# Two-layer convolution kernel: last spectra copies ahead of the next gather, and two tile transposes ahead of the first products in place of fillers

## The chip, the cores and the metric

The kernel runs on 1 core of one Trainium2 chip. The metric is the device time of one execution in microseconds (us), the median over the runs of a version. Engines: PE is TensorE (matmuls and transposes), PEld its weight load, DVE is VectorE, ACT is ScalarE, POOL is GpSimd, SP issues most of the DMAs.

## What is computed

The input is x, 16 images of 64 channels of 128 x 128, in f32. Each of two layers normalises x by groups of channels and adds a convolution of it to x:

```
x = x + _L0_conv_ref(_gn(x), conv_w, conv_b, bias)     # 3x3 conv + a truncated-FFT conv
x = x + _L1_conv_ref(_gn(x), weight_re, weight_im)     # tiled transform conv
```

The change lies in layer 1, whose core is

```
tiles = 10 x 10 windows at a stride of 8 (16 x 16 of them per image)
Xre, Xim = transform(tiles)                       # one 100 x 100 matrix over a tile's pixels
Yre = einsum('blixy,oixy->bloxy', Xre, weight_re) - einsum(..., Xim, weight_im)
Yim = einsum(..., Xre, weight_im) + einsum(..., Xim, weight_re)
out = the inner 8 x 8 pixels of inverse_transform(Yre, Yim)
```

## The kernel before

Images follow one another, and each engine has its own list of instructions, written out by hand; they are ordered between engines by semaphores alone. While layer 1 works on image i, pieces of layer 0 of image i+1 (statistics, its DFTs) are put between.

Layer 1 goes in two halves (grp 0 and 1) of 64 tile pairs each. A pair holds two tiles of 100 pixels for 64 channels each on 128 partitions. The stages of a half:

- gather (DVE, L602): one copy writes 8 tile pairs (128 x 800) from the normalised image xn (in u2, printed u) to one of two buffers tb (in s_x, printed s_x). There are 16 gathers per image; gather n waits until the transposes that read the buffer's old contents are done.
- transposes (PE, L1025): 4 tile pairs per fill into one of the banks ps2 and ps3; 16 fills per half, k = 0 to 31 per image. Fill k needs gather k//2 and that ACT has emptied the same bank (t1_done of k-2).
- pixel copies (ACT, L773): the bank to px (in xp), one of two buffers.
- forward transform (PE, L1038): 4 matmuls per fill from px, against the 100 x 100 matrix fwd, into pw0 or pw1 (each two banks, so two fills go into one). It increments px_used.
- spectra copies (DVE, L621, and for the lower half of odd fills ACT, L786): pw to spec (in s_x). There are 8 of these double fills per half; DVE does 4 copies for an even one and 2 for an odd one, and in `spectra` a gather stands in front of the copies of each.
- products (PE, L1057): 50 matmuls in 13 fills of up to 4 against wf, into the four banks wide0 to wide3, which are the same banks as pw0 and pw1. ACT empties each (L801), which increments fq_done. Products of a half wait for all spectra copies of that half.
- transposes back (L1082), split into two f16 parts (ACT L812, DVE L633), inverse transform (L1109), addition to xr (DVE L643).

Between the forward transforms of the first half and its products PE runs six filler matmuls (`keep_busy`, L870, 128x128, into ps3), whose results nobody reads. At the half's boundary DVE computes the statistics of the next image (L501, 16 instructions, then L507), PE averages them over groups with one matmul (`mean`, L864), and DVE goes on with them (L513 to L515); a second `mean` stands at n == 2 of the second half. After the first half's products PE runs `mean`, two fills of transposes (k = 16 and 17), and then the second half's first forward transform, which waits for all 13 product copies of ACT (fq_done) and for the pixel copy of fill 16. A matmul of f32 shows as two records in the trace, a transpose as one.

Of the kernel before, what the change touches and what calls it, by code (L numbers as in the profile page):

```python
# [9 lines left out]
P = 128  # L10
# [6 lines left out]
PX = N_FREQ * N_FREQ  # L17
# [11 lines left out]
T1_FILLS = PAIRS // GRP // 4  # L29
FW_FILLS = T1_FILLS // 2  # L30
# [117 lines left out]
def conv_preact_kernel(nc, x, p_w, q_w, cw, w_mix, conv_b, bias, c_ident, c_ident16, c_gmean, c_fwd,  # L148
# [11 lines left out]
    with ctx:  # L160
# [10 lines left out]
        px = [xp[:, 4 * W * r:4 * W * r + 4 * W] for r in (2, 3)]  # L171
# [6 lines left out]
        tb = [s_x[:, SLOTS * P + 8 * PX * r:SLOTS * P + 8 * PX * (r + 1)] for r in range(2)]  # L178
# [20 lines left out]
        ident, ident16 = sb("ident", [P, P]), sb("ident16", [P, P], f16)  # L199
# [44 lines left out]
        tb_ready = sem("tb_ready")  # L244
# [8 lines left out]

        T1_ALL, FW_ALL, FQ_ALL = GRP * T1_FILLS, GRP * FW_FILLS, GRP * FQ_FILLS
        TB_ALL = T1_ALL // 2
        T2_ALL, IN_ALL = GRP * T2_FILLS, GRP * IN_FILLS
        XH_CHUNKS = C // 4
        XH_BUFS = 12
# [7 lines left out]
        def upto(it, u, per_image, k=0):  # L266


            return it * (U * per_image) + (u * per_image + k)
# [220 lines left out]
        def _(dve):  # L490
# [114 lines left out]
            def spectra(it, u, grp, more):  # L605


                for n in range(FW_FILLS):
                    k = grp * FW_FILLS + n
                    if more and grp and n == 2:  # L610
                        constant_term(it, u + 1)
                    if k + 2 < TB_ALL:
                        gather(it, u, k + 2)
                    dve.wait_ge(px_used, upto(it, u, T1_ALL, 2 * (k + 1)))
                    if n == 0 and grp > 0:
                        dve.wait_ge(fq_full, upto(it, u, FQ_ALL, grp * FQ_FILLS))
                    for h in ((1,) if n % 2 else (0, 1)):
                        src = pw[n % 2][C * h:C * h + C, :, 0:4 * PX].rearrange("p b (t v f) -> p v f b t", v=2, f=SLOTS)
                        for v in range(2):
                            dst = spec[C * v:C * v + C, :, 64 * h + 8 * n:64 * h + 8 * n + 8].rearrange("p f (b t) -> p f b t", b=2)  # L620
                            ins = dve.tensor_copy(dst, src[:, v])  # L621
                    ins.then_inc(fw_odd_upper if n % 2 else fw_even, 1)
                    if more and grp and n == 0:
                        variance(it, u + 1, 0)

# [72 lines left out]
        def _(act):  # L698
# [57 lines left out]
            def coefficients(it, u):  # L756

                for n in range(8):
                    act.wait_ge(ft_full, upto(it, u, 8, n + 1))
                    act.copy(ft[:, :, 8 * n:8 * n + 8],  # L760
                             wide[n % 4].bitcast(f16).rearrange("p (o h) -> p h o", h=H)).then_inc(ft_done, 1)

            def pixels_and_spectra(it, u, grp, more):
                for n in range(T1_FILLS + 1):
                    if more and grp and n == 5:
                        root(it, u + 1, 0)
                    if n < T1_FILLS:
                        k = grp * T1_FILLS + n
                        act.wait_ge(t1_full, upto(it, u, T1_ALL, k + 1))
                        if k >= 2:  # L770

                            act.wait_ge(px_used, upto(it, u, T1_ALL, k - 1))
                        act.copy(px[n % 2][0:PX, :], ps[2 + n % 2][0:PX, :]).then_inc(t1_done, 1)  # L773

                    if n < 4:
                        continue
                    m = (n // 4) * 2 - 1
                    k = grp * FW_FILLS + m
                    if n % 4 == 0:
                        act.wait_ge(px_used, upto(it, u, T1_ALL, 2 * (k + 1)))  # L780
                        if m == 1 and grp > 0:
                            act.wait_ge(fq_full, upto(it, u, FQ_ALL, grp * FQ_FILLS))
                    for v in (range(2) if n == T1_FILLS else range(n % 4, n % 4 + 1) if n % 4 < 2 else ()):
                        src = pw[1][0:C, :, 0:4 * PX].rearrange("p b (t v f) -> p v f b t", v=2, f=SLOTS)
                        dst = spec[C * v:C * v + C, :, 8 * m:8 * m + 8].rearrange("p f (b t) -> p f b t", b=2)
                        ins = act.copy(dst, src[:, v])  # L786
                        if v == 1:
                            ins.then_inc(fw_odd_lower, 1)
# [28 lines left out]
            def image(it, u, more):  # L817
                if more:

                    rows_dft(it, u + 1)  # L820
                root(it, u, 1)
                normalised(it, u)
                if more:
                    spectrum(it, u + 1)
                pixels_and_spectra(it, u, 0, more)
                products(it, u, 0)
                pixels_and_spectra(it, u, 1, more)
                if more:
                    spectrum_normalised(it, u + 1)
                transposed(it, u, 0, more)  # L830
                products(it, u, 1)
                transposed(it, u, 1, more)
                if more:
                    high_parts(it, u + 1)
                    coefficients(it, u + 1)
# [24 lines left out]
        def _(pe):  # L860
# [6 lines left out]
            def keep_busy(count, bank):  # L867

                for _ in range(count):
                    pe.matmul(bank[:, 0:P], ident[:, :], ident[:, :], start=True, stop=True)  # L870
# [81 lines left out]
            def convolve(it, u, more):  # L952
# [56 lines left out]
                if more:  # L1009
                    rows_dft_transposed(it, u + 1, range(3, 4))  # L1010
                    keep_busy(6, wide[1])

            def pixels_and_spectra(it, u, grp, more):

                for n in range(T1_FILLS + 1):
                    if more and grp and n == 2:
                        mean(it, u + 1, 0, 1)
                    if n < T1_FILLS:
                        k = grp * T1_FILLS + n
                        if k >= 2:  # L1020
                            pe.wait_ge(t1_done, upto(it, u, T1_ALL, k - 1))
                        pe.wait_ge(tb_ready, upto(it, u, TB_ALL, k // 2 + 1))
                        for j in range(4):
                            tile = tb[(k // 2) % 2][:, PX * (4 * (k % 2) + j):PX * (4 * (k % 2) + j) + PX]
                            ins = pe.transpose(ps[2 + n % 2][0:PX, P * j:P * j + P], tile, ident[:, :])  # L1025
                        ins.then_inc(t1_full, 1)
                    if n >= 1:
                        m = n - 1
                        k = grp * FW_FILLS + m // 2
                        if m % 2 == 0 and k >= 2:  # L1030

                            for done in ((fw_odd_upper, fw_odd_lower) if k % 2 else (fw_even,)):
                                pe.wait_ge(done, upto(it, u, FW_ALL // 2, k // 2))
                        if m == 0 and grp == 1:
                            pe.wait_ge(fq_done, upto(it, u, FQ_ALL, FQ_FILLS))
                        pe.wait_ge(t1_done, upto(it, u, T1_ALL, grp * T1_FILLS + m + 1))
                        for j in range(4):
                            ins = pe.matmul(pw[(m // 2) % 2][:, m % 2, PX * j:PX * j + PX],  # L1038
                                            px[m % 2][0:PX, P * j:P * j + P], fwd[0:PX, :], start=True, stop=True)
                        ins.then_inc(px_used, 1)  # L1040

            def products(it, u, grp, more, inverses=False):


                if grp == 0:
                    keep_busy(6, ps[3])
                for done in (fw_even, fw_odd_upper, fw_odd_lower):
                    pe.wait_ge(done, upto(it, u, FW_ALL // 2, (grp + 1) * FW_FILLS // 2))
                for n in range(FQ_FILLS):
                    k = grp * FQ_FILLS + n  # L1050
                    if n >= 4:
                        pe.wait_ge(fq_done, upto(it, u, FQ_ALL, k - 3))
                    if n == 3 and inverses and more:

                        pe.wait_ge(z_done, upto(it, u + 1, 1, 1))
                    for j in range(min(4, SLOTS - 4 * n)):
                        ins = pe.matmul(wide[n % 4][:, P * j:P * j + P], spec[:, 4 * n + j, :], wf[:, 4 * n + j, :],  # L1057
                                        start=True, stop=True)
                    ins.then_inc(fq_full, 1)
                    if inverses and n >= FQ_FILLS - IN_FILLS - 1:  # L1060
                        m = n - (FQ_FILLS - IN_FILLS - 1)
                        if m == 0:
                            qt_written(it, u, 0)
                        if m < IN_FILLS:
                            inverse(it, u, 0, m)
# [141 lines left out]
```

## Time and profile before

| | us |
|---|---|
| median of 3 runs | 2569.69 |
| lowest and highest of them | 2559.27 and 2576.85 |
| the profiled execution | 2587.95 |
| its span | 2586.2 |

| engine | busy, us | share of the span |
|---|---|---|
| PE | 2413.6 | 93% |
| PEld | 1959.3 | 76% |
| DVE | 1812.4 | 70% |
| ACT | 1262.4 | 49% |
| POOL | 718.0 | 28% |

Mean granted clock of TensorE: 0.968 of full speed. The profile's page gives averages over the span; where PE waits, and for whom, is read from the timeline of single stretches.

### The profile page before, as it was taken

To read this page: it belongs to the slowest core of one execution; us is meant where nothing else is said; L and a number is where in the kernel's file an instruction comes from. 1 tells how busy PE (TensorE), PEld (TensorE's weight loads), DVE (VectorE), ACT (ScalarE), POOL (GpSimd) and SP (SyncE) were. 2 spreads that over 40 slices of the span, in tenths; PEclk is the share of its full clock that TensorE was granted. 3 is DMA by queue.
4 is the path that set the end of the run, shared out by engine and by line. 5 is a ranking of instruction groups with operands and counts; after the bars stand their busy time and mean duration, and the time that the engine had idled before them with its cause. 6 is when DMAs were issued, how large, how long until landed. Compare 5 with 4: busy or idle time off the path is not lost.

```text
span 2586.2 us, 65632 instructions
## 1 busy us (share of the span) xinstructions
PE 2413.6 (93%) x27876; PEld 1959.3 (76%) x27876; DVE 1812.4 (70%) x3219; ACT 1262.4 (49%) x2194; POOL 718.0 (28%) x984
## 2 busy tenths in 40 slices
PE   1799999999999999999999999999999999999987
PEld 1488695978869688695977869688695978869686
DVE  2377676777758677576777768677776876758755
ACT  1256354554636446364554636456354654636444
POOL 3515123141420415113151330415123141420410
PEclk8799999999999999999999999999999999999989
DMA  9504517063450714518063360714427062360402
GB/s 262 177 13 125 138 52 211 14 185 65 112 151 18 207 40 115 148 35 218 12 176 87 86 177 14 220 30 135 128 58 205 14 184 66 107 156 14 119 1 66
DMA packets 221702, 280.79 MB, mean 109 GB/s; under 512 B 15588, under 2 KB 212708, under 8 KB 212964
## 3 DMA queue, kind: packets, MB, share of 16 engines
q1 hardware_dynamic: 219680, 275.05, 39.5%
q8 instruction: 222, 3.64, 0.6%
q10 hardware_dynamic: 1732, 1.54, 0.2%
q14 instruction: 68, 0.56, 0.1%
HBM read 209.42 MB, written 67.11 MB: 107 GB/s over the span
## 4 chain that ended last, share of the span: by engine, by line
PE 78%; DVE 13%; issue 3%; ACT 3%; SPq 2%; POOL 0%; DMA 0%; DVEq 0%; POOLq 0%; ACTq 0%
PE pw L1057 14%; PE pw L1038 14%; PE ps L964 9%; PE ps L1109 7%; PE ps L1025 7%; DVE u L633 6%; PE ps L970 5%; PE ps L1082 4%; DVE s_x L621 4%; PE ps L980 3%; PE pw L883 3%; PE pw L948 2%; PE pw L904 2%; PE pw L920 2%; PE pw L870 1%
## 5 line engine op out<-in xcount | busy, mean ns | idle before, releaser
L420 POOL TENSOR_TENSOR pairs<-s_x 128x504 f32<-128x504 f32 (+1 forms) x272 | 278.1, 1023 | 1045.4 <-DMA s_x<-in_x_dram 835.8
L1038 PE MATMUL pw<-fwd,xp 100*128 100x100 f32 x4096 | 544.7, 278 | 11.3 <-DVE s_x L621 5.5
L1038 PEld LDWEIGHTS pw<-fwd,xp 100*128 100x128 f32 x4096 | 510.4, 196 | 22.8 <-DVE s_x L621 9.5
L621 DVE COPY s_x<-pw 64x400 f32<-64x400 f32 x768 | 439.9, 573 | 124.7 <-PE pw L1038 115.9
L773 ACT COPY xp<-ps 100x512 f32<-100x512 f32 x512 | 297.7, 585 | 286.5 <-PE ps L1025 285.5
L1057 PE MATMUL pw<-wf,s_x 128*128 128x128 f32 x3200 | 394.9, 279 | 8.6 <-issue 8.6
L1057 PEld LDWEIGHTS pw<-wf,s_x 128*128 128x128 f32 x3200 | 371.1, 192 | 12.0 <-issue 11.2
L801 ACT COPY u<-pw 128x512 f32<-128x512 f32 (+1 forms) x416 | 235.2, 569 | 281.3 <-PE pw L1057 281.3
L633 DVE TENSOR_TENSOR u<-ps,u 100x512 f16<-100x512 f32 x512 | 313.3, 682 | 47.3 <-ACT u L812 44.5
L1025 PE MATMUL ps<-ident,s_x 128*100 128x128 f32 x2048 | 321.5, 284 | 15.0 <-DVE s_x L602 14.7
L501 DVE BATCH_NORM_STATS2 st<-xr 128x6 f32<-128x512 f32 x512 | 318.3, 682 | 22.7 <-DMA xr<-in_x_dram 17.9
L572 DVE TENSOR_TENSOR xr<-ps,xr 128x512 f32<-128x512 f32 x256 | 164.7, 685 | 235.9 <-PE ps L980 235.9
L1082 PE MATMUL ps<-ident,u 128*100 128x128 f32 x2048 | 278.5, 278 | 12.9 <-ACT u L801 7.4
L812 ACT CAST u<-ps 100x512 f16<-100x512 f32 x512 | 278.9, 594 | 14.0 <-PE ps L1082 11.7
L1082 PEld LDWEIGHTS ps<-ident,u 128*100 128x100 f32 x2048 | 214.4, 128 | 88.3 <-DVE u L633 63.1
L1025 PEld LDWEIGHTS ps<-ident,s_x 128*100 128x100 f32 x2048 | 248.6, 141 | 19.2 <-issue 17.5
L964 PE MATMUL ps<-s_x,ws 128*64 128x512 f32 x1024 | 245.4, 597 | 0.7 <-DVE xr L572 0.7
L643 DVE TENSOR_TENSOR xr<-ps,xr 128x512 f32<-128x512 f32 x256 | 172.6, 689 | 102.7 <-PE ps L1109 101.4
L708 ACT COPY u<-pw 128x512 f32<-128x512 f32 x64 | 37.5, 586 | 402.6 <-PE pw L883 402.6
L1109 PE MATMUL ps<-inv,u 100*128 100x64 f16 x6144 | 210.8, 194 | 15.2 <-DVE u L633 11.9
L1109 PEld LDWEIGHTS ps<-inv,u 100*128 100x128 f16 x6144 | 203.4, 99 | 25.0 <-DVE u L633 18.1
L602 DVE COPY s_x<-u 128x800 f32<-128x800 f32 x256 | 171.7, 676 | 65.5 <-POOL u L452 29.1
(83 smaller groups left out, 2389.5 us busy)
## 6 DMA issues: line engine op xcount, KB each, us to landing
xr<-in_x_dram SPq DMA_DIRECT2D x64, 1024.0 KB, 16.5
out_dram<-xr SPq DMA_DIRECT2D x64, 1024.0 KB, 10.3
s_x<-in_x_dram SPq DMA_DIRECT2D x496, 128.0 KB, 3.0
xp<-in_x_dram SPq DMA_DIRECT2D x128, 256.0 KB, 5.2
u<-in_x_dram SPq DMA_DIRECT2D x128, 256.0 KB, 5.0
wf<-in_p_w_dram SPq DMA_DIRECT2D x1, 3200.0 KB, 11.6
xr<-in_q_w_dram SPq DMA_DIRECT2D x1, 3200.0 KB, 18.7
s_x<-in_x_dram SPq DMA_DIRECT2D x16, 96.0 KB, 2.5
```

The lines of the kernel that those rows point to most:

```text
L420: pool.tensor_tensor(two[:, :, 1:W - 1], dst[:, :, 0:W - 2], dst[:, :, 2:W], ALU.add).then_inc(pool_step, 1)
L501: return dve.bn_stats(st[:, m, :], x1[:, 4 * m:4 * m + 4, :].rearrange("p r w -> p (r w)"))
L621: ins = dve.tensor_copy(dst, src[:, v])
L633: dve.tensor_tensor(low, ps[(n + 2) % 4][0:PX, :].rearrange("p (o h t) -> p t h o", o=4, h=2), high, ALU.subtract).then_inc(t2_low, 1)
L773: act.copy(px[n % 2][0:PX, :], ps[2 + n % 2][0:PX, :]).then_inc(t1_done, 1)
L812: act.copy(qt[0][0:PX, :, :, 4 * n:4 * n + 4], ps[(n + 2) % 4][0:PX, :].rearrange("p (o h t) -> p t h o", o=4, h=2)).then_inc(t2_high, 1)
L964: pe.matmul(banks[par][C * h:C * h + C, :], ws[:, C * par:C * par + C], s[:, r:r + 4, :].rearrange("p r w -> p (r w)"), start=True, stop=F ...
L1025: ins = pe.transpose(ps[2 + n % 2][0:PX, P * j:P * j + P], tile, ident[:, :])
L1038: ins = pe.matmul(pw[(m // 2) % 2][:, m % 2, PX * j:PX * j + PX], px[m % 2][0:PX, P * j:P * j + P], fwd[0:PX, :], start=True, stop=True)
L1057: ins = pe.matmul(wide[n % 4][:, P * j:P * j + P], spec[:, 4 * n + j, :], wf[:, 4 * n + j, :], start=True, stop=True)
L1082: ins = pe.transpose(ps[(n + 2) % 4][0:PX, P * j:P * j + P], yt[:, 4 * n + j, :], ident[:, :])
L1109: ins = pe.matmul(ps[n % banks][:, KEPT * j:KEPT * j + KEPT], qt[v][0:PX, t, :, :].rearrange("p h o -> p (h o)"), inv[0:PX, KEPT * w:KEPT ...
```

## The change

1. DVE: in the first half, at the last of the eight double fills (k = 7), the gather (of tiles for the second half, gather 9) stands behind the two spectra copies instead of in front of them.
2. PE: the transposes of fills 16 and 17 stand behind the first half's last forward transform, ahead of the fillers; the second half begins with the forward transform of fill 16. The fillers are two instead of six and go to bank ps0.
3. ACT: the pixel copies of fills 16 and 17 stand behind the first half's last spectra copies, ahead of the product copies.

The core of the diff:

```diff
+        T1_AHEAD = 2
...
-                    if k + 2 < TB_ALL:
+                    if k + 2 < TB_ALL and k != FW_FILLS - 1:
                         gather(it, u, k + 2)
                     dve.wait_ge(px_used, upto(it, u, T1_ALL, 2 * (k + 1)))
...
                     ins.then_inc(fw_odd_upper if n % 2 else fw_even, 1)
+                    if k == FW_FILLS - 1:
+                        gather(it, u, k + 2)
...
+            def pixels(it, u, k):
+                act.wait_ge(t1_full, upto(it, u, T1_ALL, k + 1))
+                if k >= 2:
+                    act.wait_ge(px_used, upto(it, u, T1_ALL, k - 1))
+                act.copy(px[k % 2][0:PX, :], ps[2 + k % 2][0:PX, :]).then_inc(t1_done, 1)
...
-                    if n < T1_FILLS:
...
+                    if grp * T1_AHEAD <= n < T1_FILLS:
+                        pixels(it, u, grp * T1_FILLS + n)
...
                 pixels_and_spectra(it, u, 0, more)
+                for n in range(T1_AHEAD):
+                    pixels(it, u, T1_FILLS + n)
                 products(it, u, 0)
...
+            def tiles(it, u, k):
+
+                if k >= 2:
+                    pe.wait_ge(t1_done, upto(it, u, T1_ALL, k - 1))
+                pe.wait_ge(tb_ready, upto(it, u, TB_ALL, k // 2 + 1))
+                for j in range(4):
+                    tile = tb[(k // 2) % 2][:, PX * (4 * (k % 2) + j):PX * (4 * (k % 2) + j) + PX]
+                    ins = pe.transpose(ps[2 + k % 2][0:PX, P * j:P * j + P], tile, ident[:, :])
+                ins.then_inc(t1_full, 1)
...
-                    if n < T1_FILLS:
...
+                    if grp * T1_AHEAD <= n < T1_FILLS:
+                        tiles(it, u, grp * T1_FILLS + n)
...
                 if grp == 0:
-                    keep_busy(6, ps[3])
+                    for n in range(T1_AHEAD):
+                        tiles(it, u, T1_FILLS + n)
+                    keep_busy(2, ps[0])
```

On PE, around the first half's products (L1025 of before is L1027 after, L1038 is L1048, L870 is L877, L1057 is L1069, L864 is L871). Before:

```order
L1038 MATMUL pw<-fwd,xp 128x100 x8
L870 MATMUL ps<-ident 128x128 x6
L1057 MATMUL pw<-wf,s_x 128x128 x50
L864 MATMUL ps<-sm,gmean 128x1
L1025 MATMUL ps<-ident,s_x 100x128 x8
L1038 MATMUL pw<-fwd,xp 128x100 x4
```

After:

```order
L1048 MATMUL pw<-fwd,xp 128x100 x8
L1027 MATMUL ps<-ident,s_x 100x128 x8
L877 MATMUL ps<-ident 128x128 x2
L1069 MATMUL pw<-wf,s_x 128x128 x50
L871 MATMUL ps<-sm,gmean 128x1
L1048 MATMUL pw<-fwd,xp 128x100 x4
```

The eight transposes moved from behind the products and the mean to in front of the fillers, and four fillers are gone.

On DVE, at the end of the first half (the gather is L602 before and L603 after, the spectra copies L621 and L622). Before:

```order
L621 COPY s_x<-pw 64x50x8 x4
L602 COPY s_x<-u 128x800
L621 COPY s_x<-pw 64x50x8 x2
L501 BN_STATS st<-xr 128x6 x16
L283 COPY carry<-carry 128x1
L507 BN_AGGR sm<-st 128x2
```

After:

```order
L622 COPY s_x<-pw 64x50x8 x6
L603 COPY s_x<-u 128x800
L502 BN_STATS st<-xr 128x6 x16
L284 COPY carry<-carry 128x1
L508 BN_AGGR sm<-st 128x2
```

The gather stands behind the last two copies of the half, directly in front of the statistics.

## Rows read from the trace of the kernel before

**Rows 1.** The page, the chain that ended last: shares by engine, by line.
```profile
PE 78%; DVE 13%; issue 3%; ACT 3%; SPq 2%; POOL 0%; DMA 0%; DVEq 0%; POOLq 0%; ACTq 0%
```
**Rows 2.** Waits of PE (engine, tile, line, releaser: us in total, times, longest).
```profile
PE pw L1057 <- issue: 8.6, 16, 0.5
...
PE pw L1038 <- ACT xp L773: 5.5, 17, 0.3
```
**Rows 3.** Timeline of PE around the products (start us, us, what, idle before).
```profile
1255.51 1.97 PE L1038 MATMUL pw<-fwd,xp 100*128 100x100 f32 x16
1257.32 1.53 PE L870 MATMUL ps<-ident 128*128 128x128 f32 x12
1259.39 11.40 PE L1057 MATMUL pw<-wf,s_x 128*128 128x128 f32 x100 [0.54 <-issue]
1270.62 0.28 PE L864 MATMUL ps<-sm,gmean 128*128 128x1 f32 x2
1270.77 1.06 PE L1025 MATMUL ps<-ident,s_x 128*100 128x128 f32 x8
1272.16 1.11 PE L1038 MATMUL pw<-fwd,xp 100*128 100x100 f32 x8 [0.33 <-ACT xp L773]
1273.10 0.30 PE L864 MATMUL ps<-sm,gmean 128*128 128x1 f32 x2
```
**Rows 4.** Timeline of DVE in the same stretch.
```profile
1255.27 2.33 DVE L621 COPY s_x<-pw 64x400 f32<-64x400 f32 x4 [0.61 <-PE pw L1038]
1257.63 0.58 DVE L602 COPY s_x<-u 128x800 f32<-128x800 f32 x1
1258.13 1.16 DVE L621 COPY s_x<-pw 64x400 f32<-64x400 f32 x2
1259.32 9.59 DVE L501 BATCH_NORM_STATS2 st<-xr 128x6 f32<-128x512 f32 x16
...
1269.02 0.58 DVE L507 BATCH_NORM_AGGREGATE sm<-st 128x2 f32<-128x96 f32 x1
...
1274.79 2.33 DVE L621 COPY s_x<-pw 64x400 f32<-64x400 f32 x4 [2.35 <-PE pw L1038]
```
**Rows 5.** Timeline of ACT in the same stretch.
```profile
1257.52 0.98 ACT L786 COPY s_x<-pw 64x400 f32<-64x400 f32 x2 [1.23 <-PE pw L1038]
1260.55 0.59 ACT L801 COPY u<-pw 128x512 f32<-128x512 f32 x1 [2.05 <-PE pw L1057]
...
1270.38 0.86 ACT L801 COPY u<-pw 128x512 f32<-128x512 f32 x2 [0.31 <-PE pw L1057]
1271.43 1.07 ACT L773 COPY xp<-ps 100x512 f32<-100x512 f32 x2 [0.19 <-PE ps L1025]
```
**Rows 6.** Timeline of PE behind the second half's products.
```profile
1323.80 0.69 PE L1057 MATMUL pw<-wf,s_x 128*128 128x128 f32 x4
1324.95 1.30 PE L1082 MATMUL ps<-ident,u 128*100 128x128 f32 x10 [0.46 <-ACT u L801]
```
**Rows 7.** Timeline of PE, products of images 1 and 16, and of three between.
```profile
167.51 11.40 PE L1057 MATMUL pw<-wf,s_x 128*128 128x128 f32 x100 [0.54 <-issue]
...
1106.70 11.40 PE L1057 MATMUL pw<-wf,s_x 128*128 128x128 f32 x100 [0.54 <-issue]
...
1412.97 11.40 PE L1057 MATMUL pw<-wf,s_x 128*128 128x128 f32 x100 [0.54 <-issue]
...
2494.83 11.40 PE L1057 MATMUL pw<-wf,s_x 128*128 128x128 f32 x100 [0.54 <-issue]
```
**Rows 8.** Stretches: us, busy (x) of PE, PEld, DVE, ACT, POOL; clock; DMA share, GB/s.
```profile
1231.50:1235.00 3.50, 3.11 (x28) 2.95 (x28) 2.83 (x10) 1.92 (x4) 0.56 (x1) 1.00 0.06 14
1385.40:1388.80 3.40, 3.40 (x18) 3.12 (x17) 1.58 (x4) 1.99 (x4) 1.87 (x3) 0.51 0.00 0
760.80:771.00 10.20, 9.82 (x47) 9.50 (x47) 4.86 (x8) 2.92 (x7) 8.65 (x11) 0.50 0.00 0
1325.00:1334.20 9.20, 9.11 (x68) 6.43 (x68) 7.95 (x14) 8.45 (x15) 8.37 (x11) 1.00 0.93 274
```
**Rows 9.** Timeline of PE, the same six records with and without full clock.
```profile
1233.69 0.92 PE L870 MATMUL pw<-ident 128*128 128x128 f32 x6
...
1385.49 1.63 PE L870 MATMUL pw<-ident 128*128 128x128 f32 x6
```

More of the change, by code:

```diff
@@ L766, in pixels_and_spectra @@
                         root(it, u + 1, 0)
-                    if n < T1_FILLS:
[L768 to L773, printed above, removed]
+                    if grp * T1_AHEAD <= n < T1_FILLS:
+                        pixels(it, u, grp * T1_FILLS + n)
                     if n < 4:
@@ L1017, in pixels_and_spectra @@
                         mean(it, u + 1, 0, 1)
-                    if n < T1_FILLS:
[L1019 to L1026, printed above, removed]
+                    if grp * T1_AHEAD <= n < T1_FILLS:
+                        tiles(it, u, grp * T1_FILLS + n)
                     if n >= 1:
```

## The prediction

> **What bounds the kernel now.** I began with the page's chain of work that ended last: PE holds 78% of it and DVE 13% [rows 1]. So a change is worth what it takes out of PE's line. The view of waits then tells where PE stands idle in every image, and two of its entries lie at the boundary that the change touches: the products L1057 wait 16 times, 8.6 us in total, and the forward transform L1038 waits 17 times for ACT's pixel copy L773, 5.5 us in total [rows 2]. All 16 images have the first. For the reasons I read one image's boundary on the timelines of PE, DVE and ACT [rows 3 to 5].
>
> First gap. PE's last forward transform ends at 1255.51 + 1.97 = 1257.48, twelve filler records follow until 1257.32 + 1.53 = 1258.85, and the products begin at 1259.39 [rows 3]. The page puts the 0.54 us to "issue", but the products wait for the half's last spectra copies: on DVE these end at 1258.13 + 1.16 = 1259.29, 0.10 before the products start [rows 4]. ACT's share of these copies ends earlier, at 1257.52 + 0.98 = 1258.50 [rows 5]. In front of DVE's copies stands the gather, 1257.63 for 0.58 us, although the data of the copies were ready at 1257.48. So the gather is on PE's path.
>
> Second gap. The products end at 1259.39 + 11.40 = 1270.79, the next forward transform starts at 1272.16, 1.37 later [rows 3]. In that time PE runs the mean and eight transposes (1.06 us), and waits 0.33 us for the first pixel copy, which ACT starts at 1271.43 behind the last product copies, which end at 1270.38 + 0.86 = 1271.24 [rows 3, 5]. Fills 16 and 17 need nothing of the products; they stand late.
>
> **The change part by part.** (a) DVE, gather behind the copies. The four copies before end at 1255.27 + 2.33 = 1257.60, so the last two start at about 1257.63 in the gather's place and end at 1257.63 + 1.16 = 1258.79 [rows 4]. With the 0.10 us of above the products may start at 1258.89 to 1258.90: 0.49 us earlier. The gather then runs from 1258.79 to about 1259.37, and the statistics L501 start at 1259.3 to 1259.4, as now, since DVE has the same work in another order. Who waits for the gather: fills 18 and 19, which PE reaches at 1272 or later. It is hidden by the whole of the products, at no cost.
>
> (b) PE, eight transposes and four filler records in place of twelve filler records. The trace shows twelve fillers in 1.53 us and eight transposes in 1.06 us [rows 3]; starts of one to the next are thus about 0.11 us for either kind, and 8 + 4 = 12 records again. PE is done at about 1258.8 as now, 0.1 before DVE lets it go. Could it be later? The transposes wait for t1_done of fills 14 and 15, which ACT has given before the last forward transforms could run, and for gather 8, which lies two gathers back. Even at 1.06 + 0.5 us with nothing overlapped PE ends at 1257.32 + 1.56 = 1258.88. So the bound from DVE stands: the first gap gives 0.49. From below: if a fill's start costs PE 0.1 to 0.2 more, it gives 0.3. From above: with DVE's wake-up gone no more than 0.54.
>
> (c) ACT, two pixel copies (1.07 us) before the product copies. They start at 1258.50 behind the spectra copies and end at 1259.57 [rows 5]. The first product copy starts now at 1260.55, 1.16 after the products' start, so at 1260.06 then: ACT is free 0.5 us before. No cost.
>
> (d) Behind the products. PE runs the mean and then the forward transform of fill 16, whose pixels have long been copied. It must still wait for all 13 product copies, as it writes into their banks. ACT ends them at 1271.24, 0.45 behind the end of the products [rows 3, 5]. What PE does after such a wait stands in the trace at the second half: products end at 1323.80 + 0.69 = 1324.49, the next PE work starts at 1324.95 after a wait of 0.46 for the last L801 [rows 6]. From the other side, the wake-up of L1038 by L773 now: the first of the two copies ends about 1271.43 + 0.58 = 1272.01, PE starts at 1272.16, which is 0.15 where the rows 6 have 0.05. So the gap of 1.37 becomes 0.46 to 0.60, and gives 0.77 to 0.91. I take 0.84, the middle, as both ends are the same kind of wait.
>
> (e) The mean and the statistics. The mean needs L507, which ends at 1269.02 + 0.58 = 1269.60 [rows 4]; PE comes to it at 1270.62 now [rows 3] and at 1270.13 then, with 0.5 us left. If that cover were gone, every 0.1 us of lateness would be 0.1 us per image. The second mean stands behind the first forward transform, at 1273.10 now [rows 3], 1271.8 then; DVE's steps between need under 1 us after the first mean, so it doesn't wait.
>
> (f) Does the second half take up what comes earlier? DVE waits 2.35 us for the forward transform before its first copies, at 1274.79 [rows 4], so it follows PE. The next gather waits for fills 16 and 17, which are earlier. DMA requests of the next image and POOL's box sums are released by PE's own progress and move with it.
>
> **Sum.** 0.49 + 0.84 = 1.33 us per image, 16 images: 21.3 us. On the profiled execution that is 2587.95 - 21.3 = 2566.7, 0.82%. That execution lies 18 us above the median of the runs shown, so I take the same 21.3 us from the median: 2569.7 - 21.3 = 2548.4. The bounds of the parts give (0.3 + 0.77) x 16 = 17 us to (0.54 + 0.91) x 16 = 23 us.
>
> **What the clock adds.** The products start at 167.51 in image 1 and 2494.83 in image 16 [rows 7], 155.15 us per image on average, but from 1106.70 to 1259.39 it is 152.69 and to 1412.97 it is 153.58 [rows 3, 7]. One cause is the granted clock near the start of the first half: 1.00 in one image, 0.51 in a stretch of 3.4 us in the next, 0.50 over 10.2 us in another [rows 8]. Six records take 0.92 us at the one and 1.63 us at the other [rows 9]. How much of it an image gets varies, also between executions: 2559 to 2588 us. The change doesn't touch that place, but moves it in time. So I can't say the sign; an image more or less by a 3.4 us stretch is worth up to 3.4 / 2 = 1.7 us, and in 6 of 16 images about 10 us.
>
> Of transposes the Trainium skill says something that speaks against (b), in "TensorE: Matmul & The Clock Gate", part 4 on PE-mode transposes: they don't count as activity for the clock in the way matmuls do. By that rule eight transposes where matmuls were could drop the clock ahead of the products. The trace has a harder case: the 64 transposes L1082 from 1325.0 to 1334.2, with the clock at 1.00 throughout [rows 8]. The measurement decides; I keep the case as a rival.
>
> **Rivals.**
> 1. Forecast: both gaps shrink as worked out, clock losses about as before: 2548 (2541 to 2558). Chance 0.57.
> 2. Both shrink, and the half-clock stretches become fewer as well, by some 6 us or more: 2533 to 2543. For it: one image shows none at all. Chance 0.22.
> 3. Only the first gap goes. Something else holds the forward transform to nearly where it is, such as the wait for the product copies: 0.49 x 16 = 8 us, 2562. Against it: ACT's copies end at a time that I can read. Also here: more half-clock stretches take back about 13 us. Chance 0.16.
> 4. Slower. Low clock directly behind the moved transposes: at half clock the products, 11.40 us, would take about 22.8, 11.4 x 16 = 182 us more and 2731 in all. It decides from 1.33 us per image on: a stretch of 3.4 us at half clock within the products, 1.7 us x 16 = 27, gives 2576, and from 2.9 us per image on it is slower by over 1%. Against it: the clock is 1.00 in all that follows transposes now. Chance 0.03.
> 5. No change in effect, because the copies aren't what the products wait for and ACT holds the second gap: 2570. Against it: the 0.10 us of above. Chance 0.02.
>
> **Numbers.** The range 2534 to 2564 takes in cases 1 and most of 2 and 3. A difference under 1%, 25.7 us, is about what a measurement of this kernel can't tell from none. The sum is 21.3, so case 1 falls within 1%, but for some of its edge; of case 2 most goes beyond. Faster by over 1%: 0.30; within 1%: 0.67; slower: 0.03.
>
> **What would show it.** In the profile after: products start 0.10 us behind DVE's last spectra copies, 1.57 us instead of 2.07 behind the start of the transposes; the next forward transform starts 11.9 us instead of 12.77 behind the products' start, with its wait now put to ACT L801; ACT's first product copy doesn't move against the products. I am wrong if the mean waits for L507, if the clock in the products is below 1.00, or if the gain comes back as DVE waits later in the second half.

## The result and the profile after

| | before | after |
|---|---|---|
| median of 20 runs, us | 2574.19 | 2557.92 |
| lowest to highest, us | 2559.27 to 2582.21 | 2547.02 to 2570.50 |
| span of the profiled execution, us | 2586.2 | 2560.9 |

Ratio after to before: 0.9931, 95% interval 0.9915 to 0.9946. That is 18 us less (14 to 22), 0.7%, within 1%. The time before is here taken over 20 runs; the median of three, from which the prediction started, was 4.5 us lower.

The waits of PE in the changed kernel (line, releaser: us in total, times, longest), where the two waits of [rows 2] stood:

```profile
PE pw L1048 <- issue: 7.0, 16, 0.5
...
PE pw L1048 <- ACT xp L771: 0.5, 2, 0.2
```

The products (L1069) have left the list. The forward transform waits for the pixel copy L771 twice instead of 17 times, and 16 times for something that the view calls "issue". The timeline of PE at the boundary of one image, against [rows 3]:

```profile
1238.29 1.97 PE L1048 MATMUL pw<-fwd,xp 100*128 100x100 f32 x16
1240.10 1.04 PE L1027 MATMUL ps<-ident,s_x 128*100 128x128 f32 x8
1240.97 0.61 PE L877 MATMUL ps<-ident 128*128 128x128 f32 x4
1241.68 11.40 PE L1069 MATMUL pw<-wf,s_x 128*128 128x128 f32 x100
1252.92 0.28 PE L871 MATMUL ps<-sm,gmean 128*128 128x1 f32 x2
1253.63 1.11 PE L1048 MATMUL pw<-fwd,xp 100*128 100x100 f32 x8 [0.43 <-issue]
```

The same stretch of DVE, against [rows 4]:

```profile
1238.05 3.53 DVE L622 COPY s_x<-pw 64x400 f32<-64x400 f32 x6 [0.61 <-PE pw L1048]
1241.61 0.58 DVE L603 COPY s_x<-u 128x800 f32<-128x800 f32 x1
1242.10 9.59 DVE L502 BATCH_NORM_STATS2 st<-xr 128x6 f32<-128x512 f32 x16
...
1251.79 0.58 DVE L508 BATCH_NORM_AGGREGATE sm<-st 128x2 f32<-128x96 f32 x1
...
1256.27 2.33 DVE L622 COPY s_x<-pw 64x400 f32<-64x400 f32 x4 [2.02 <-PE pw L1048]
```

And of ACT, against [rows 5]:

```profile
1240.30 0.98 ACT L791 COPY s_x<-pw 64x400 f32<-64x400 f32 x2 [1.22 <-PE pw L1048]
1241.30 1.07 ACT L771 COPY xp<-ps 100x512 f32<-100x512 f32 x2
1242.85 0.59 ACT L806 COPY u<-pw 128x512 f32<-128x512 f32 x1 [0.47 <-PE pw L1069]
...
1252.67 0.86 ACT L806 COPY u<-pw 128x512 f32<-128x512 f32 x2 [0.31 <-PE pw L1069]
```

What to see: the spectra copies end at 1238.05 + 3.53 = 1241.58, the products start 0.10 later, 1.42 us behind the end of the last forward transform (1240.26); before it was 1.91 (1259.39 - 1257.48). That is 0.49 us. From the products' start to the next forward transform it is 11.95 us instead of 12.77: 0.82 us. ACT's last product copy ends at 1253.53, 0.10 before the forward transform starts, so I read "issue" here as the wait for that copy; the run e7_banks below tests it. All 16 images show both numbers within 0.02 us, except that in the last image the second was 12.60 before (no mean stands there). The boundary gives 1.31 us per image, 21 us in all (20.8 with the smaller gain of the last image). The whole gives 16 by the medians and 18 by the ratio, with the 21 inside the interval of 14 to 22. The experiments ask whether the whole really holds the 21.

### The profile page after: what moved, and what is told of

It reads as the page before. It is cut to its first block, busy times and chain, and to the rows that moved or that the text cites. A ratio compares the mean times of both kernels' runs of the same rounds, so it can differ in the third digit from the quotient of the medians.

```text
span 2560.9 us, 65376 instructions
## 1 busy us (share of the span) xinstructions
PE 2395.4 (94%) x27748; PEld 1942.5 (76%) x27748; DVE 1812.0 (71%) x3219; ACT 1263.3 (49%) x2194; POOL 720.1 (28%) x984
## 3 DMA queue, kind: packets, MB, share of 16 engines
q10 hardware_dynamic: 1732, 1.54, 0.2%
## 4 chain that ended last, share of the span: by engine, by line
PE 75%; DVE 16%; issue 3%; ACT 2%; SPq 2%; POOL 0%; DMA 0%; DVEq 0%; POOLq 0%; ACTq 0%
PE pw L1069 15%; PE pw L1048 13%; PE ps L971 9%; PE ps L1121 7%; DVE u L636 6%; PE ps L1027 6%; DVE s_x L622 6%; PE ps L977 5%; PE ps L1094 4%; PE ps L987 3%; PE pw L890 3%; PE pw L955 2%; PE pw L911 2%; PE pw L927 2%; DVE s_x L603 1%
## 5 line engine op out<-in xcount | busy, mean ns | idle before, releaser
L1048 PE MATMUL pw<-fwd,xp 100*128 100x100 f32 x4096 | 548.1, 279 | 13.4 <-issue 7.0
L622 DVE COPY s_x<-pw 64x400 f32<-64x400 f32 x768 | 440.2, 573 | 131.8 <-PE pw L1048 122.6
L1048 PEld LDWEIGHTS pw<-fwd,xp 100*128 100x128 f32 x4096 | 513.8, 197 | 22.7 <-DVE s_x L622 10.1
L771 ACT COPY xp<-ps 100x512 f32<-100x512 f32 x512 | 298.1, 586 | 293.1 <-PE ps L1027 291.7
L1069 PE MATMUL pw<-wf,s_x 128*128 128x128 f32 x3200 | 394.9, 279 | 1.6
L1069 PEld LDWEIGHTS pw<-wf,s_x 128*128 128x128 f32 x3200 | 371.1, 192 | 4.9 <-issue 4.1
L806 ACT COPY u<-pw 128x512 f32<-128x512 f32 (+1 forms) x416 | 235.5, 570 | 255.6 <-PE pw L1069 255.6
L1027 PE MATMUL ps<-ident,s_x 128*100 128x128 f32 x2048 | 322.8, 285 | 16.1 <-DVE s_x L603 15.6
L1027 PEld LDWEIGHTS ps<-ident,s_x 128*100 128x100 f32 x2048 | 248.5, 140 | 21.6 <-issue 19.9
L603 DVE COPY s_x<-u 128x800 f32<-128x800 f32 x256 | 173.1, 682 | 45.4 <-POOL u L453 36.5
```

The lines of the kernel that those rows point to most:

```text
L771: act.copy(px[k % 2][0:PX, :], ps[2 + k % 2][0:PX, :]).then_inc(t1_done, 1)
L1027: ins = pe.transpose(ps[2 + k % 2][0:PX, P * j:P * j + P], tile, ident[:, :])
```

## Experiments

Each was compared with executions of the kernel before on the same chip. "Local" numbers are two distances on PE's timeline: from the end of the last forward transform to the products, and from the products' start to the next forward transform. Before: 1.91 and 12.77. After: 1.42 and 11.95. The chip was not the same for all of them, so a comparison of two experiments with each other is looser than their ratios to before: on three chips the median of before was 2575.6, 2578.2 and 2581.1 us.

### The DVE part alone

```diff
+                    if k + 2 < TB_ALL and k != FW_FILLS - 1:
...
+                    if k == FW_FILLS - 1:
+                        gather(it, u, k + 2)
```

> The kernel before with the DVE part alone: gather 9 behind the last two spectra copies of the first half; PE and ACT as before. My theory: the products start 0.49 us earlier behind the last forward transform (1.42 us behind its end instead of 1.91), the next forward transform stays 12.77 us behind the products' start, 7.8 us in all (ratio about 0.997). Rival: the products wait for something else than these copies, and nothing moves (1.91 us, ratio 1.000).

```profile
1243.78 1.10 PE L1040 MATMUL pw<-fwd,xp 100*128 100x100 f32 x8
1244.72 1.53 PE L872 MATMUL ps<-ident 128*128 128x128 f32 x12
1246.30 11.40 PE L1059 MATMUL pw<-wf,s_x 128*128 128x128 f32 x100
...
1259.07 1.11 PE L1040 MATMUL pw<-fwd,xp 100*128 100x100 f32 x8 [0.33 <-ACT xp L775]
```

Local: 1.42 and 12.77, as my theory had it. Moving this one copy moved the products, so they did wait for the spectra copies. Whole: 2575.3 us, ratio 1.0005 (0.9979 to 1.0031). The local gain is there in every image, but the whole shows none of its 7.8 us (a ratio of 0.997, which lies outside the interval). Its runs had a mean granted clock of 0.9690, those of before on the same chip 0.9712; what this costs is worked out below.

### The PE and ACT part alone

```diff
# the changed kernel, with in spectra:
-                    if k + 2 < TB_ALL and k != FW_FILLS - 1:
+                    if k + 2 < TB_ALL:
...
-                    if k == FW_FILLS - 1:
-                        gather(it, u, k + 2)
```

> The changed kernel with the gather back in front of the copies: only PE's eight transposes and ACT's two pixel copies are moved, and the fillers are two. My theory: products 1.91 us behind the last forward transform as before, next forward transform 11.95 us behind the products' start instead of 12.77, 0.82 us per image, 13.1 us in all (ratio about 0.995). Rival, that the two parts need each other (the gather late in DVE keeps the early transposes back): less than 0.4 us per image.

The timeline of PE:

```profile
1246.13 1.04 PE L1025 MATMUL ps<-ident,s_x 128*100 128x128 f32 x8
1247.00 0.61 PE L875 MATMUL ps<-ident 128*128 128x128 f32 x4
1248.20 11.40 PE L1067 MATMUL pw<-wf,s_x 128*128 128x128 f32 x100 [0.58 <-DVE s_x L622]
1259.43 0.28 PE L869 MATMUL ps<-sm,gmean 128*128 128x1 f32 x2
1260.15 1.10 PE L1046 MATMUL pw<-fwd,xp 100*128 100x100 f32 x8 [0.43 <-issue]
```

Local: 1.91 and 11.95. Here the wait in front of the products is put to DVE's copies by name. Whole: 2566.2 us, ratio 0.9965 (0.9935 to 0.9994), 9 us, where 13.1 was expected; the interval, 2 to 17 us, holds both. The two parts are independent locally: 0.49 and 0.82.

### Fillers added and taken away

```diff
-                    keep_busy(2, ps[0])
+                    keep_busy(8, ps[0])      # the next: 14; the third: the line is gone
```

> The changed kernel with six filler matmuls more (eight instead of two, twelve records more), so that PE reaches the products later than DVE's copies are done: from the row of twelve fillers and the 0.54 us of slack they start about 1.0 us later per image, 16 to 17 us in all. Theory A, times add up: the time comes back to that of the kernel before within 5 us (ratio 0.999 to 1.001). Theory B, the granted clock takes part of what PE gains or gives part of what it loses, since the same work falls at another time: the time differs from the sum by over 5 us, and the sum of half-clock stretches differs from that of the kernel before by over twice as much.

```profile
1237.73 1.77 PE L1048 MATMUL pw<-fwd,xp 100*128 100x100 f32 x14
...
1240.22 1.95 PE L877 MATMUL ps<-ident 128*128 128x128 f32 x16
1242.01 11.33 PE L1069 MATMUL pw<-wf,s_x 128*128 128x128 f32 x100
...
1253.89 1.11 PE L1048 MATMUL pw<-fwd,xp 100*128 100x100 f32 x8 [0.43 <-issue]
```

Local: 2.50 and 11.88 (the products themselves take 11.33 us here instead of 11.40), so 1.01 us per image or 16 us more than the changed kernel. Whole: 2573.5 us, ratio 0.9997 (0.9968 to 1.0027), 15.5 above the changed kernel's 2557.9 and the time of before, as theory A has it.

> The changed kernel with 12 filler matmuls more (14 instead of two, 24 records more). The run with six more put the products at 2.50 us behind the last forward transform instead of 1.42, so twelve more should put them at 3.8 us: 2.35 us per image less a little, 37 us in all against the changed kernel. Theory A, times add up: ratio to before about 1.006 (2557.9 + 37 = 2595 against 2575 to 2580). Theory B, the granted clock gives back or takes what PE's work gains or loses, also in the sum over many executions: differs from this by over 8 us.

```profile
1244.83 1.88 PE L1048 MATMUL pw<-fwd,xp 100*128 100x100 f32 x15
...
1250.55 11.33 PE L1069 MATMUL pw<-wf,s_x 128*128 128x128 f32 x100
...
1262.43 1.11 PE L1048 MATMUL pw<-fwd,xp 100*128 100x100 f32 x8 [0.43 <-issue]
```

Local: 3.84 and 11.88, 2.35 us per image, 37.6 us more than the changed kernel. Whole: 2595.2 us, ratio 1.0071 (1.0041 to 1.0100); 2557.9 + 37.6 = 2595.5. Within an interval of some 8 us to either side, PE's work in this place counts in full.

> The changed kernel without the two fillers: eight transposes, then PE idles until DVE's copies are done. My theory, what bounds the products are DVE's copies: they start 1.42 us behind the end of the last forward transform, as with the fillers, and the whole is as the changed kernel (ratio to before 0.992 to 0.996). Rival, from the Trainium skill's page TensorE: Matmul & The Clock Gate, part 4 (transposes don't count as activity for the clock as matmuls do): with nothing but transposes and idle time ahead of them the products show a granted clock below 1.00 and take more than 11.40 us in some images; one such stretch of half clock costs up to 1.7 us per image, so ratio 1.000 or above.

```profile
1243.07 1.04 PE L1027 MATMUL ps<-ident,s_x 128*100 128x128 f32 x8
1244.65 11.40 PE L1068 MATMUL pw<-wf,s_x 128*128 128x128 f32 x100 [0.54 <-DVE s_x L622]
```

And the stretch of the products (us, busy of PE, PEld, DVE, ACT, POOL; granted clock):

```profile
1244.65:1256.00 11.35, 11.35 (x102) 11.35 (x102) 10.66 (x19) 7.51 (x14) 0.00 (x0) 1.00 0.01 1
```

Local: 1.42 and 11.95, the same as with two fillers, with 0.54 us of idle time in their place; the products take 11.40 us at full clock. Whole: 2564.5 us, ratio 0.9950 (0.9922 to 0.9978), in the band that I gave, and with the interval overlapping that of the change. At the boundary the two fillers left are hidden: without them neither local number moves. Whether they help the clock elsewhere is open. The mean clock over these runs was the lowest of all (0.9684), but with the banks rotated (below) it was 0.9708 with the fillers and without. Transposes and idle time alone ahead of the products did not bring the clock down here, so the Trainium skill's rule on transposes ("TensorE: Matmul & The Clock Gate", part 4) does not decide this place.

### Where the rest is: the granted clock

The local numbers repeat to 0.02 us, the whole scatters by 20 us and more. The single executions carry their mean granted clock; over the runs of the five experiments so far, of the change, and of before on the same chips (131 executions, one level per kernel and a common slope) the time falls by 2.2 us for each 0.001 of mean clock. At one and the same clock of 0.970 this line gives 2579 for before, 2574 for the DVE part alone, 2567 for the PE and ACT part alone, 2559 for the change (the same without fillers) and 2596 for twelve fillers more: differences of -5, -12, -20 and +17, against local sums of -7.8, -13.1, -21.0 and +16.6 (six fillers more: 2576, so -3 against -4.8). Such a difference is uncertain by 2 to 3 us. By this slope the lower clock of the runs with the DVE part alone, 0.9690 against 0.9712, costs some 5 us, and this is most of what its whole lacked. For the change itself the clock explains little: 0.9701 over 20 runs, against 0.9710 over 64 of before. That would be 2 us by the slope, but single executions lie anywhere from 0.965 to 0.980, so this difference is not clear of noise, and no loss to the clock is shown.

One place where the clock falls comes back in nearly every image: the end of the column DFT of the next image (L911 after), at the start of the first half. That DFT is 16 matmuls that move 32 columns each, the last ten of them in the first line below. In the profiled executions the clock fell there at 14 of the 15 DFTs that stand between images before, and at 13 of 15 after. In the changed kernel one image has:

```profile
1365.61 2.40 PE L911 MATMUL pw<-dft,u 128*128 128x32 f32 x20
1367.84 1.08 PE L877 MATMUL pw<-ident 128*128 128x128 f32 x6
1369.14 1.92 PE L1027 MATMUL ps<-ident,s_x 128*100 128x128 f32 x8 [0.21 <-DVE s_x L603]
```

and as a stretch, with the clock of 0.50 in it:

```profile
1368.60:1378.70 10.10, 9.89 (x47) 9.30 (x47) 4.75 (x8) 2.96 (x6) 8.67 (x11) 0.50 0.00 0
```

The suspected cause is these narrow matmuls, and two experiments took it away. The first exchanges the operands of those 16 matmuls:

```diff
-                    ins = pe.matmul(wide[0][:, 32 * kx:32 * kx + 32], b_t[:, 2 * kx:2 * kx + 2, :].rearrange("p k c -> p (k c)"),
-                                    dft[:, :], start=True, stop=True)
+                    r, col = 32 * (kx // 4), P * (kx % 4)
+                    ins = pe.matmul(wide[0][r:r + 32, col:col + P], dft[:, :],
+                                    b_t[:, 2 * kx:2 * kx + 2, :].rearrange("p k c -> p (k c)"), start=True, stop=True)
```

> The changed kernel, where the 16 matmuls of the next image's column DFT, just ahead of the place where the clock falls in nearly every image, have their operands exchanged: 128 columns move instead of 32, the count stays 16. What follows gets these numbers in another layout, so layer 0 of images 2 to 16 is computed from wrong spectra; the work is otherwise the same. Theory A, the half-clock stretches at the start of the first half come from PE's thin work there: they become rarer, the mean granted clock rises from 0.970 to 0.98 or above, and as the runs so far show 2.2 us for each 0.001 of clock, the time falls by 20 us or more against the changed kernel (ratio to before below 0.986). Theory B, they come from elsewhere: clock and time as in the changed kernel within 5 us.

Whole: 2529.8 us, ratio 0.9812 (0.9773 to 0.9850), mean clock over its runs 0.986. A stretch of the same length, from the end of the DFT on, is at full clock:

```profile
1349.30:1359.40 10.10, 8.80 (x78) 8.39 (x77) 7.13 (x14) 6.12 (x12) 7.85 (x12) 1.00 0.00 0
```

In 10.1 us it holds 78 matmul records where the changed kernel's stretch holds 47. None of the 15 DFTs between images has the fall of the clock behind it any more. Theory A stands. The exchange also makes the weight load short (the last twenty records take 1.54 us instead of 2.40), so the next ones keep the operands and move the 32 columns four times over.

### The same comparison with a quiet clock

```diff
-                    ins = pe.matmul(wide[0][:, 32 * kx:32 * kx + 32], b_t[:, 2 * kx:2 * kx + 2, :].rearrange("p k c -> p (k c)"),
-                                    dft[:, :], start=True, stop=True)
+                    col = P * (kx % 4)
+                    ins = pe.matmul(wide[kx // 4][:, col:col + P].rearrange("p (r n) -> p r n", r=4),
+                                    b_t[:, 2 * kx:2 * kx + 2, :].rearrange("p k c -> p (k c)"),
+                                    dft[:, :].unsqueeze(1).to_broadcast([P, 4, 2 * TRUNC]), start=True, stop=True)
...
-                act.copy(u_t, wide[0].rearrange("p (kx q n) -> p q kx n", q=4, n=8)).then_inc(uu_out, 1)
+                for b in range(4):
+                    src = wide[b].rearrange("p (kx r q n) -> p r q kx n", kx=4, r=4, q=4)
+                    ins = act.copy(u_t[:, :, 4 * b:4 * b + 4, :], src[:, 0])
+                ins.then_inc(uu_out, 1)
...
-                keep_busy(3, wide[1])
+                keep_busy(3, ps[3])
```

> The kernel before, and each of the 16 matmuls of the next image's column DFT moves its 32 columns four times over (128 columns), into four banks instead of one; ACT takes the first quarter of each with four copies instead of one. The result is the same. If the half-clock stretches at the start of the first half come from the thin columns there, and not from the exchange of operands of e9_columns_wide, they go here too: mean clock 0.983 or above, time 25 to 35 us below the kernel before (ratio 0.986 to 0.990), less some 3 us for the copies. Rival, that a matmul's weight load of 128 columns in front of each is what counts: clock stays at 0.971.

PE in the kernel before with this edit, at the DFT (L908) and behind it:

```profile
1357.89 2.48 PE L908 MATMUL pw<-dft,u 128*128 128x128 f32 x20
1360.21 0.83 PE L873 MATMUL ps<-ident 128*128 128x128 f32 x6
1361.42 1.05 PE L1030 MATMUL ps<-ident,s_x 128*100 128x128 f32 x8 [0.39 <-DVE s_x L602]
```

And the stretch behind it:

```profile
1360.20:1370.30 10.10, 9.48 (x85) 9.06 (x84) 7.14 (x13) 6.34 (x15) 8.14 (x12) 1.00 0.01 2
```

Its twenty records take 2.48 us, as 32 columns did at full clock (2.40 above), the six fillers behind take 0.83 us instead of 1.08, the eight transposes 1.05 instead of 1.92. No DFT between images has the fall behind it here either. Whole: 2546.7 us, ratio 0.9870 (0.9839 to 0.9901), mean clock 0.987. The weight loads are those of before, so it was not the short weight load of the exchange that kept the clock up; what is left in common to both edits is that these matmuls move 128 columns instead of 32.

> e13_before_wide_dft with the DVE part of the change alone (gather 9 behind the last two copies). With the clock quiet the local 0.49 us per image should be seen in the whole: 7.8 us below e13_before_wide_dft, within 3 us. Rival, that the whole loses it elsewhere: no difference, as between e1_gather_only and the kernel before.

Whole: 2540.0 us, 6.7 us below e13_before_wide_dft by the medians, against 7.8 of the local sum, local numbers 1.42 and 12.77. The ranges of the two overlap by one run of each (2536.5 to 2543.3 against 2542.9 to 2553.7). The gain that the first experiment's whole did not show is there once the clock is quiet.

> e13_before_wide_dft with the whole change. With the clock quiet the sum of the local gains, 0.49 + 0.82 = 1.31 us per image or 21 us, should be seen in the whole: 18 to 24 us below e13_before_wide_dft. Rival, that something besides the clock takes part of it back: 17 us or less.

Whole: 2526.0 us, 20.8 us below e13_before_wide_dft (six runs each, 2515 to 2534 against 2543 to 2554), against 21.0 of the local sum. With six runs each such a difference is uncertain by some 6 us, so that the two agree this closely is partly luck, and the rival's 17 us is not ruled out; but no loss besides the clock is seen.

### The wait that the change leaves

The forward transform behind the products writes to wide0, and so does the last product fill; hence it waits for all 13 copies. With the fills shifted by one bank it needs copy 10 only:

```diff
-                        if m == 0 and grp == 1:
-                            pe.wait_ge(fq_done, upto(it, u, FQ_ALL, FQ_FILLS))
+                        if m < 4 and grp == 1:
+                            pe.wait_ge(fq_done, upto(it, u, FQ_ALL, FQ_FILLS - 3 + m))
...
-                        ins = pe.matmul(wide[n % 4][:, P * j:P * j + P], spec[:, 4 * n + j, :], wf[:, 4 * n + j, :],
+                        ins = pe.matmul(wide[(n + 3 * (1 - grp)) % 4][:, P * j:P * j + P], spec[:, 4 * n + j, :], wf[:, 4 * n + j, :],
...
-                    src = wide[n % 4][:, 0:nf * P].rearrange("p (k o) -> p o k", o=C)
+                    src = wide[(n + 3 * (1 - grp)) % 4][:, 0:nf * P].rearrange("p (k o) -> p o k", o=C)
```

> The changed kernel, and the 13 product fills of the first half go to the four banks in an order rotated by one (fill 12 to wide3 instead of wide0), so that the second half's first forward transform (wide0) waits for product copy 10 instead of 13, and the next three for 11, 12 and 13. My theory: the wait of 0.43 us behind the products goes, the next forward transform starts 11.4 to 11.5 us behind the products' start instead of 11.95; 0.45 to 0.55 us per image, 7 to 9 us in all against the changed kernel (ratio to before about 0.990). Rival: the second mean, two matmuls later, now waits for DVE's chain, or DVE's first copies stand back, and the gain is under 0.2 us per image.

```profile
1243.80 11.40 PE L1069 MATMUL pw<-wf,s_x 128*128 128x128 f32 x100
1255.03 0.28 PE L871 MATMUL ps<-sm,gmean 128*128 128x1 f32 x2
1255.18 1.11 PE L1048 MATMUL pw<-fwd,xp 100*128 100x100 f32 x8
1256.13 0.30 PE L871 MATMUL ps<-sm,gmean 128*128 128x1 f32 x2
```

No wait is left between the products and the forward transform, so what the view called "issue" was the wait for the product copies: 1.42 and 11.38, 0.57 us per image or 9 us. Whole: 2549.9 us, ratio 0.9898 (0.9865 to 0.9932), 8 us below the change; the intervals of the two ratios overlap. The second mean starts 0.95 us behind the start of the forward transform without a wait.

> The changed kernel with the product fills on banks rotated by one, as in e7_banks, and without the two fillers. Nothing hides behind the fillers, so I expect the timing of e7_banks: products 1.42 us behind the last forward transform, the next forward transform 11.39 us behind the products' start, ratio to before 0.987 to 0.993. Rival: without fillers and without the wait behind the products PE shows a clock below 1.00 at the boundary, ratio above 0.993.

Local the same, 1.42 and 11.38; whole 2546.6 us, ratio 0.9886 (0.9847 to 0.9924).

> e11_change_wide_dft with the product fills on banks rotated by one as in e7_banks: the fastest correct version of these parts. 9 us below e11_change_wide_dft, ratio to before 0.976 to 0.981.

Whole: 2518.8 us, ratio 0.9760 (0.9727 to 0.9794), 7 us below e11_change_wide_dft, where 9 was expected; with six runs each the 7 us alone are not clear of noise. It computes the same result as the kernel before, and beats both kernels of this study.

| kernel | median, us | ratio to before | interval |
|---|---|---|---|
| DVE part | 2575.3 | 1.0005 | 0.9979 to 1.0031 |
| PE and ACT part | 2566.2 | 0.9965 | 0.9935 to 0.9994 |
| the change | 2557.9 | 0.9931 | 0.9915 to 0.9946 |
| the change, banks rotated | 2549.9 | 0.9898 | 0.9865 to 0.9932 |
| before, wide DFT | 2546.7 | 0.9870 | 0.9839 to 0.9901 |
| DVE part, wide DFT | 2540.0 | 0.9841 | 0.9810 to 0.9871 |
| the change, wide DFT | 2526.0 | 0.9784 | 0.9746 to 0.9821 |
| the change, wide DFT, banks rotated | 2518.8 | 0.9760 | 0.9727 to 0.9794 |

## The prediction against this, step by step

- **(a) The gather behind the copies, 0.49 us.** Measured 0.49, alone and in the change, with the products 0.10 us behind the copies. The gather runs at 1241.61, under the products, and the statistics follow as before.
- **(b) Eight transposes and four filler records as twelve fillers.** Right: PE's records end at 1240.97 + 0.61 = 1241.58, at the very time of DVE's last copy. It holds with little to spare: six matmuls more take PE 1.95 - 0.61 = 1.34 us and put the products off by 1.08 (2.50 - 1.42), so 0.26 us was to spare.
- **(c) ACT's pixel copies at no cost.** Right: they end at 1242.37, the first product copy starts 0.48 later and 1.17 behind the products' start (1.16 before).
- **(d) 0.84 us behind the products, between 0.77 and 0.91.** Measured 0.82; the rest of the gap is 0.55 us (1253.63 less 1253.08), inside 0.46 to 0.60. PE starts 0.10 us behind ACT's last copy. The 0.05 that I gave for the rows 6 needs a row that they lack: ACT's last copy there ends at 1324.53 + 0.37 = 1324.90, PE starts at 1324.95. The wait is for the product copies, as said and as e7_banks shows, but the view of waits puts it to "issue" and not to ACT L806 as I had expected. I was wrong on how the profile would name it.
- **(e) The mean's cover of 0.5 us.** Right: L508 ends at 1252.37, the mean starts at 1252.92, 0.55 later.
- **(f) The second half follows.** Right: DVE's first wait is 2.02 us instead of 2.35, and with the clock quiet the whole holds 20.8 of 21.0 us, give or take some 6. Twelve fillers more cost their full 37.6 us.
- **The sum, 21.3 us.** Local 21.0. In the measured whole it is 16 by the medians and 18 by the ratio; the interval of the latter, 14 to 22, just holds the forecast. Of the clock I had the place, the row and the price, and left its effect on the change at nothing ("about as before"). The runs don't contradict that: 0.9701 against 0.9710 is not clear of noise. Whether a few us of the gain went to the clock stays open.
- **Forecast 2548.4, measured 2557.9.** Of the 9.5 us, 4.5 are the starting point: a median of three runs, where a run scatters by 20 us. The other 5 are the gain that was smaller (21.3 against 16.3). The range 2534 to 2564 held it, and within 1% was the likeliest case; but 2557.92 lies at the very edge of the 2541 to 2558 of case 1. The mechanism of the two gaps held, and the local sum was off by half a us (21.3 against 20.8). The number was off by the starting point and by what scatter or clock took, which the runs can't tell apart.
- **Rivals.** Case 2, fewer half-clock stretches, did not come, and 0.22 was much for a sign that I said I couldn't know. Case 3's first form, the forward transform held by the product copies to nearly where it was, is out by 11.95; its second, more low clock that takes back about 13 us, did not come. Case 4, half clock in the products, is refuted by 11.40 us in all images, also without fillers. My ground against it, full clock in all that follows transposes, was wider than the trace of before: the f16 transposes L948 run partly at half clock there (0.52 in 873.50 to 877.00, behind 4.05 us of idle time). Case 5 is out: the gather alone moved the products by 0.49 us, and the rotated banks took away the wait behind them.

## What to carry to other kernels

A few instructions ahead of the last copy that a long product waits for are on the path, even when the view calls the wait "issue": compare ends and starts on two engines' timelines. Work that waits for nothing belongs in a gap where fillers run. When the whole doesn't show a local gain, look at the mean clock of each execution before looking for a new wait, and make the clock quiet for the comparison. A gain of 8 us in 2570 stays within the scatter of some twelve runs here, although the timeline shows it in each of 16 images to 0.02 us.

## What the runs showed of the hardware that I had not expected

Sixteen matmuls per image that moved 32 columns each cost the kernel more than the change under study brought. With the same matmuls moving 128 columns the time of the twenty records stayed (2.48 us against 2.40), the falls of the clock behind them were gone in all images, the mean clock rose from 0.971 to 0.987, and the kernel before became 1.3% faster (0.9839 to 0.9901).

What is left at half clock lies elsewhere. In the profiled execution of e13_before_wide_dft it is 72 us (168 us before): 34 in the first 95 us, where PE waits up to 20 us for its first data, 11 at the very end, four stretches of 3.4 us in f16 transposes and the inverse transform, each beside a pause of 1.8 to 2.9 us that the view calls "issue", and 14 in the last image. There no DFT stands ahead, but PE waits 3.26 us for DVE's statistics, and the six fillers behind take 1.63 us:

```profile
2421.26 0.35 PE L867 MATMUL ps<-sm,gmean 128*128 128x1 f32 x2 [3.26 <-DVE sm L507]
...
2422.63 1.63 PE L873 MATMUL ps<-ident 128*128 128x128 f32 x6
```

What the pauses called "issue" are was not tried.
